# Way into the state loop of a two-layer Perceiver kernel: batches one by one, SiLU by exponential and logarithm, gates at the loop's end

## The chip, the core and the metric

The kernel runs on one core of a Trainium2 chip. The engines are TensorE (PE), VectorE (DVE), ScalarE (ACT), GpSimd (POOL) and SyncE (SP, which here only starts transfers). The metric is the device time of one execution in microseconds.

## The reference

Two layers work on `x` (4 batches of 128 tokens, 128 wide) with a context of 2048 tokens for each batch. Layer 0 is cross-attention with a strided mask (16 heads, one key in 16 for each), a state-space block and a gated MLP with quantised weights; layer 1 is a second cross-attention, self-attention and an MLP in 8 bits. Each block adds to `x` what it computes from the layer norm of `x`. The change is about the state-space block, with d_inner = 256, 16 states, a convolution of 4 taps:

```python
xi, res = jnp.split(x @ W_in, 2, axis=-1)
xc = causal_conv(xi, conv_w) + conv_b
u = jax.nn.silu(xc)
dbc = u @ W_x                       # step (8), B (16), C (16)
delta = jax.nn.softplus(dbc[..., :8] @ W_dt + b_dt)
h = exp(delta * A) * h + delta * B * u      # over 128 tokens, for each of 16 states
y = sum_n(h * C) + u * D
out = (y * jax.nn.silu(res)) @ W_out
```

## The kernel before

Every engine's program is written out in its own order, and semaphores with counts are all that joins them; nothing is scheduled by a tool. An engine takes its instructions strictly in the order of the code, so a wait holds all that is behind it on that engine.

Cross-attention (`attention(0)` on each engine) goes in steps `t` of one batch and four heads. PE computes scores (16 steps), DVE takes maxima (`neg_max`, L760), ACT exponentials (`probs`, L482), PE turns them (L1218), DVE copies them (`probs_T`, L782). The constants `INVERSE` to `TURN` say at which step the tail of batch 0 is due, four steps later that of the next one: the heads' products (`VALUES`), scaling (`SCALE`, `attn_T`, L791), projection (`PROJECT`), the addition to `x` (`ADD`, L797) with the moments (L690, L691), the reciprocal deviation on ACT (`RSTD`, `lnv` and `rstd`, L414 and L415), the normed `xn` (`NORM`, L695), its turn on PE (`TURN`, L1107) and the copy into `xn_pad` (L422). ACT also copies the keys of the next batch into `k_groups` (L430). `WEIGHTS` is the step at which DVE begins to reduce the five weights to be quantised; some steps later it has their inverse scales `w_inv` (L725), and POOL quantises three weights with three operations each (L378 to L380).

The way into the state loop of the kernel before: PE multiplies each tap's scaled `w_in` (`w_tap`) with `xn_pad` (`channels`), batches 0 and 1 together at step 17, batch 2 and 3 at the end, and also the gates' half of `w_in`. ACT applies SiLU to both, into `u` (L449) and `gate` (L456), for which it loads another table (L499). PE multiplies `u` with `w_x` into bank 6 (`dbc`). ACT copies the step's 8 rows (`dt_low`, L536) and the 96 rows of B and C (`bc_parts`, L537) and loads the first table again (L538). B and C are held three times, as bfloat16 parts that add up to float32; DVE makes the two lower parts (L874, L875). PE multiplies with `w_dt`, fills its time with 16 products of ones (`keep_warm`), ACT computes log(1 + exp(-|.|)) (L542 to L546), DVE adds max(., 0) to it (`delta`, L885) and multiplies with `u` (`du`, L889).

The loop has 32 rounds `k` (16 states `n`, two halves `hf`): PE spreads a row of B and C over the partitions (`spread`, banks 0 and 1 for B, bank 2 for C), ACT copies C (`c_sb`, L552) and computes the decay (L566), DVE multiplies `drive` (L896) and scans (L912), POOL multiplies the state with C (`read`, L395, three buffers), PE adds it up in bank 6 or 7 (`y`). Then DVE multiplies with `gate` (`y2`, L917), PE with `w_out`, DVE adds to `x` (L920), and the quantised MLP begins (`normed(2, .)`, `q_abs`, `q_step`, `q_mul`). Behind the loop POOL quantises the last two weights, then adds the biases `bo1` and others (L364), for which it waits until the x of the block in question is there.

## Time and profile before

| | us |
|---|---|
| median of 2 runs | 277.08 (275.01 and 279.16) |
| the profiled execution | 275.83 |
| its span, from the first to the last instruction | 274.0 |
| PE busy | 207.8 (76%) |
| DVE busy | 204.6 (75%) |
| ACT busy | 151.6 (55%) |
| POOL busy | 74.7 (27%) |
| mean granted clock of TensorE | 0.921 of full |

All positions in the text are microseconds from the start of the span. Busy shares are means over stages that are bound by different engines. A PE matmul in float32 shows as two instructions. L numbers are lines of the kernel before.

### The profile page before, as it was taken

What the parts mean: (1) busy time and instruction counts of PE and PEld (TensorE: products, weight loads), DVE (VectorE), ACT (ScalarE), POOL (GpSimd) and SP (SyncE); (2) the same over time, 40 slices, a digit from 0 to 9 for tenths busy, and PEclk for the clock granted to TensorE, in tenths of its full rate; (3) what the DMA queues carried; (4) which work ended last, traced back from release to release, by engine and by line L of the source; (5) the groups of instructions that cost most, each with busy time, mean ns of one, the idle gap of its engine ahead of it and who ended that gap; (6) DMA issues with size and microseconds to landing.
All of it is one profiled execution on the core that took longest, in us unless ns stands there. A gap on an engine that the chain in (4) does not pass through costs nothing.

```text
span 274.0 us, 4797 instructions
## 1 busy us (share of the span) xinstructions
PE 207.8 (76%) x1561; PEld 139.6 (51%) x1561; DVE 204.6 (75%) x585; ACT 151.6 (55%) x510; POOL 74.7 (27%) x73
## 2 busy tenths in 40 slices
PE   7797897888987777777817588999986889872313
PEld 4676785777541222222313445877865879751102
DVE  5478668842399999999687775597659499975675
ACT  3685857616884555555067745323547599832520
POOL 6013000098037777777880010000010000001000
PEclk9999999999889999999986999999999799985555
DMA  7999800288800000000000050000000000000001
GB/s 222 431 401 412 342 4 2 27 93 94 91 7 1 0 0 1 0 0 2 0 1 1 0 140 13 2 0 2 0 1 2 1 4 0 0 4 0 4 0 38
DMA packets 6745, 16.06 MB, mean 59 GB/s; under 512 B 320, under 2 KB 5056, under 8 KB 5696
## 3 DMA queue, kind: packets, MB, share of 16 engines
q1 hardware_dynamic: 6720, 15.75, 20.1%
q8 instruction: 13, 0.21, 0.3%
q14 instruction: 12, 0.10, 0.1%
HBM read 13.39 MB, written 2.35 MB: 57 GB/s over the span
## 4 chain that ended last, share of the span: by engine, by line
PE 36%; DVE 23%; POOL 15%; issue 11%; ACT 10%; DMA 2%; POOLq 0%; SPq 0%; DVEq 0%; ACTq 0%
PE bank L1088 31%; POOL region L395 15%; ACT probs L482 4%; PE bank L1444 3%; DVE region L765 2%; DMA cols_sb<-cols 2%; DVE region L782 2%; DVE region L734 2%; PE bank L1218 2%; DVE neg_max L760 1%; DVE xn L695 1%; ACT k_groups L430 1%; DVE ext L1052 1%; DVE stats L690 1%; DVE ext L1053 1%
## 5 line engine op out<-in xcount | busy, mean ns | idle before, releaser
L1088 PE MATMUL bank<-region,early_sb 128*128 128x512 f32 x64 | 36.0, 645 | 12.7 <-POOL region L395 12.4
L395 POOL TENSOR_TENSOR region<-region 128x512 f32<-128x512 f32 x32 | 40.5, 1268 | 14.5 <-DVE region L912 14.5
L1088 PE MATMUL bank<-k_groups,region 128*128 128x128 f32 x256 | 35.7, 285 | 4.1 <-ACT k_groups L430 1.5
L912 DVE TENSOR_TENSOR_SCAN region<-region,bank 128x512 f32<-128x512 f32 x32 | 38.5, 1207 | 0.0
L1088 PEld LDWEIGHTS bank<-k_groups,region 128*128 128x128 f32 x256 | 31.7, 196 | 7.0 <-ACT k_groups L430 3.7
L364 POOL TENSOR_TENSOR xb<-x,rows_sb 128x512 f32<-128x512 f32 x3 | 3.8, 1263 | 102.6 <-DVE x L797 44.8
L482 ACT ACTIVATE probs<-bank,neg_max 128x128 f32<-128x128 f32 x64 | 22.6, 365 | 12.1 <-DVE neg_max L760 11.9
L482 ACT ACTIVATE probs<-region,neg_max 128x128 f32<-128x128 f32 x64 | 24.9, 390 | 6.1 <-DVE neg_max L765 5.9
L1088 PEld LDWEIGHTS bank<-region,early_sb 128*128 128x128 f32 x64 | 9.5, 188 | 34.5 <-POOL region L395 34.5
L1088 PE MATMUL bank<-ctx_T_sb,region 128*32 128x128 f32 (+1 forms) x288 | 25.0, 312 | 2.0 <-DVE v_heads L702 1.6
L414 ACT ACTIVATE lnv<-mv,eps_col 128x1 f32<-128x1 f32 x24 | 7.0, 292 | 34.2 <-DVE mv L691 34.1
L782 DVE COPY region<-bank 128x512 f32<-128x512 f32 x32 | 21.8, 682 | 3.8 <-PE bank L1218 3.8
L552 ACT ACTIVATE region<-bank 128x512 f32<-128x512 f32 x16 | 9.5, 595 | 24.2 <-POOL region L395 24.2
L1218 PE MATMUL bank<-early_sb,probs 128*128 128x128 f32 x128 | 20.2, 281 | 2.1 <-ACT probs L482 1.5
L896 DVE TENSOR_TENSOR bank<-region,bank 128x512 f32<-128x512 f32 x32 | 21.4, 672 | 0.0
L566 ACT ACTIVATE region<-region,a_neg 128x508 f32<-128x508 f32 x32 | 21.2, 708 | 0.0
L765 DVE CUSTOM_DVE_ANT_0 region<-bank,region 128x128 f32<-128x128 f32 x64 | 14.5, 282 | 6.0 <-PE bank L1088 6.0
L760 DVE TENSOR_REDUCE neg_max<-bank 128x4 f32<-128x512 f32 x16 | 11.0, 687 | 9.0 <-PE bank L1088 8.9
L1019 DVE COPY region<-bank 128x512 f32<-128x512 f32 x16 | 10.9, 685 | 8.1 <-PE bank L1444 8.1
L1088 PEld LDWEIGHTS bank<-region,ctx_sb 128*128 128x128 f32 x128 | 15.4, 192 | 2.9 <-issue 2.9
L1218 PEld LDWEIGHTS bank<-early_sb,probs 128*128 128x128 f32 x128 | 14.7, 144 | 4.2 <-ACT probs L482 2.1
L1088 PE MATMUL bank<-region,ctx_sb 128*128 128x128 f32 x128 | 15.6, 275 | 0.0
(198 smaller groups left out, 411.1 us busy)
## 6 DMA issues: line engine op xcount, KB each, us to landing
ctx_sb<-ctx SPq DMA_DIRECT2D x4, 1024.0 KB, 24.5
ctx_T_sb<-ctx_T SPq DMA_DIRECT2D x3, 1024.0 KB, 10.3
late_sb<-late SPq DMA_DIRECT2D x1, 2416.0 KB, 18.7
bias_scratch<-bias_vec SPq DMA_DIRECT2D x1, 2040.0 KB, 24.8
ctx_T_sb<-ctx_T SPq DMA_DIRECT2D x2, 512.0 KB, 5.9
region<-bias_scratch SPq DMA_DIRECT2D x1, 1024.0 KB, 5.6
early_sb<-early SPq DMA_DIRECT2D x1, 512.0 KB, 3.7
region<-taps SPq DMA_DIRECT2D x1, 512.0 KB, 19.1
```

What stands on the lines that cost most here:

```text
L395: done(pool.tensor_tensor(read[:, k % 3, :], state[:, k % 3, :], c_sb[:, n % 2, :], ALU.mult), "read")
L482: ins = act.activation(probs[:, w % 4, j, :], src[:, j, :], ACT.Exp, bias=neg_max[:, w % 4, j:j + 1], scale=1.0 if ph == 0 else -1.0, accu ...
L552: done(act.activation(c_sb[:, n % 2, :], bank[2][:, :], ACT.Copy), "c_sb")
L566: done(act.activation(dst, src, ACT.Exp, scale=a_neg[:, hf, n:n + 1]), "decay")
L760: done(dve.tensor_reduce(neg_max[:, w % 4, :], src, AX, ALU.max, negate=True), "neg_max")
L765: ins = dve.tensor_tensor_reduce(neg_biased[:, t % 3, j, :], src[:, j, :], rel_bias[:, HG * g + j, :], -1.0, HIGHEST, ALU.add, ALU.min, ne ...
L782: done(dve.tensor_copy(probs_T[:, w % (2 * NG)].rearrange("p h k -> p (h k)"), bank[3 + w % 2][:, :]), "probs_T_sb")
L896: done(dve.tensor_tensor(bank[3 + k % 3][:, :], du[:, hf, :], bank[n % 2][:, :], ALU.mult), "drive")
L912: done(dve.tensor_tensor_scan(state[:, k % 3, :], decay[:, k % NDA, :], bank[3 + k % 3][:, :], 0.0, ALU.mult, ALU.add), "state")
L1019: done(dve.tensor_copy(p2_T[:, w % 4].rearrange("p c q -> p (c q)"), bank[4 + w % 2][:, :]), "p2T_sb")
L1088: return pe.matmul(dst, lhsT, rhs, start=start, stop=stop)
L1218: ins = pe.transpose(bank[3 + w % 2][:, j * P:j * P + P], probs[:, w % 4, j, :], ident)
```

## The change

- **Steps.** `PROJECT`, `ADD`, `RSTD` and `NORM` come a step earlier, in both attentions, and DVE scales ahead of the copy of `probs_T`. `WEIGHTS` comes a step earlier. Cross-attention's loop ends at step 15, and the tails of batches 2 and 3 are written out behind it, with the state block's first work among them.
- **Convolution.** Each batch is convolved by itself (`convolve(b, hf)`, 128 columns): batch 0 at step 15, batch 1 between the tails, 2 and 3 behind. DVE adds `conv_b`, clamps at -80 (`clamped`) and writes `du` as a store for it.
- **SiLU of u.** ACT computes exp(-log(1 + exp(-x))) (`sigmoids`, three operations of 256 columns), POOL multiplies it with x for batches 0 to 2, behind its nine quantising operations, DVE for batch 3. So no table is loaded ahead of the loop.
- **State inputs.** `w_x` is applied batch by batch (`state_inputs`), `w_dt` for three batches (`FIRST`, 384 columns) and the last one. The bias is added by DVE (`biased`), the log terms come in three pieces of 384, 256 and 384 columns, and POOL makes the lower parts of `bc_parts` (`lower_parts`). `skip` is made long before. The filler products go.
- **Gates.** Their product is made at full width, 512 columns for each half, behind the addition of round 29 into banks 0 and 2, and ACT applies SiLU behind its last decay, with a table load ahead and one behind.
- **POOL.** `add_bias(3)` stands ahead of the last two weights. Stores x4 to x6 share memory with x0 to x2.

```diff
-INVERSE, INVERSE_T, VALUES, SCALE, PROJECT, ADD, RSTD, NORM, TURN = 6, 7, 8, 9, 10, 11, 11, 12, 13
+INVERSE, INVERSE_T, VALUES, SCALE, PROJECT, ADD, RSTD, NORM, TURN = 6, 7, 8, 9, 9, 10, 10, 11, 13
+STEPS = 4 * NB, NG * (NB - 1) + NORM + 1
...
-WEIGHTS = 9
+WEIGHTS = 8
...
                 quantise_weight(i)
-            pool.wait_ge(S["delta"], DH)
-            pool.wait_ge(S["u"], DH * len(SSM_GROUPS))
-            done(pool.tensor_tensor(du[:, 1, :], delta[:, 1, :], u[:, 1, :], ALU.mult), "du_rest")
+            for b in range(3):
+                pool.wait_ge(S["sig"], b + 1)
+                done(pool.tensor_tensor(u[:, :, piece(b)], du[:, :, piece(b)], sig[:, :, piece(b)], ALU.mult), "u")
+            def lower_parts(i, cols):
+                pool.wait_ge(S["bc_rest"], i + 1)
+                done(pool.tensor_copy(bc_parts[0:2 * BC, cols], bc_rest[0:2 * BC, cols]), "bc_parts")
+                pool.wait_ge(S["bc_parts"], 2 * i + 1)
+                link(pool.tensor_tensor(bc_rest[0:BC, cols], bc_rest[0:BC, cols], bc_parts[0:BC, cols], ALU.subtract))
+                done(pool.tensor_copy(bc_parts[0:BC, cols], bc_rest[0:BC, cols]), "bc_parts")
+            lower_parts(0, slice(0, FIRST))
+            lower_parts(1, slice(FIRST, T))
...
+            add_bias(3, "bo1")
             for i in (3, 4):
                 quantise_weight(i)
-            add_bias(3, "bo1")
             add_bias(4, "b_proj")
...
+            def sigmoids(i):
+                act.wait_ge(S["xc"], i + 1)
+                link(act.activation(sig[:, :, piece(i)], du[:, :, piece(i)], ACT.Exp, scale=-1.0))
+                link(act.activation(sig[:, :, piece(i)], sig[:, :, piece(i)], ACT.Ln, bias=1.0))
+                done(act.activation(sig[:, :, piece(i)], sig[:, :, piece(i)], ACT.Exp, scale=-1.0), "sig")
+            def high_parts(i, at, cols):
...
+                act.wait_ge(S["dt_sb"], i + 1)
+                n = cols.stop - cols.start
+                done(act.activation(bc_parts[:, cols], bank[at][0:3 * BC, 0:n], ACT.Copy), "bc_hi")
+            def log_terms(i, hfs, cols):
+                act.wait_ge(S["dt_sum"], i + 1)
+                link(act.activation(sp[:, hfs, cols], delta[:, hfs, cols], ACT.Abs))
+                link(act.activation(sp[:, hfs, cols], sp[:, hfs, cols], ACT.Exp, scale=-1.0))
+                done(act.activation(sp[:, hfs, cols], sp[:, hfs, cols], ACT.Ln, bias=1.0), "sp_exp")
...
             done(act.activation(a_rates, a_rates, ACT.Copy, scale=-1.0), "a_neg")
             attention(0)
-            channel_inputs(0)
-            channel_inputs(1)
-            gates(0)
-            gates(1)
-            channel_inputs(2)
-            gates(2)
-            for hf in range(DH):
-                done(act.activation(skip[:, hf, :], ident, ACT.Copy, scale=C("d_skip", hf)), "skip")
-            act.wait_ge(S["dbc_ps"], 1)
-            done(act.activation(dt_low[96:96 + DTR, :], bank[6][96:96 + DTR, :], ACT.Copy), "dt_sb")
-            done(act.activation(bc_parts[:, :], bank[6][0:3 * BC, :], ACT.Copy), "bc_hi")
-            act.preload_act_table_set("natural_log_exp_and_others")
-            for hf in range(DH):
-                act.wait_ge(S["dt_ps"], hf + 1)
-                done(act.activation(sp[:, hf, 0, :], bank[4 + hf][:, :], ACT.Abs, bias=C("b_dt", hf)), "sp_abs")
-            for hf in range(DH):
-                act.wait_ge(S["sp_abs"], hf + 1)
-                link(act.activation(sp[:, hf, 2, :], sp[:, hf, 0, :], ACT.Exp, scale=-1.0))
-                done(act.activation(sp[:, hf, 1, :], sp[:, hf, 2, :], ACT.Ln, bias=1.0), "sp_exp")
+            copy_xn_T(1, 1)
+            heads_out(2)
+            sigmoids(0)
+            rsqrt_var(1, 2)
+            heads_out(3)
+            rsqrt_var(1, 3)
+            for b in range(1, NB):
+                sigmoids(b)
+            high_parts(0, 3, slice(0, FIRST))
+            log_terms(0, slice(0, 1), slice(0, FIRST))
+            high_parts(1, 4, slice(FIRST, T))
+            log_terms(1, slice(0, DH), slice(FIRST, T))
+            log_terms(2, slice(1, 2), slice(0, FIRST))
             def copy_c(n):
                 act.wait_ge(S["c_ps"], n + 1)
...
                 if k == 0:
                     copy_c(0)
+            act.preload_act_table_set("silu_and_others")
+            for hf in range(DH):
+                act.wait_ge(S["gates_ps"], hf + 1)
+                done(act.activation(gate[:, hf, :], bank[2 * hf][:, :], ACT.Silu), "gate_sb")
+            act.preload_act_table_set("natural_log_exp_and_others")
             for b in range(NB):
...
+            def clamped(b):
+                dve.wait_ge(S["conv_ps"], DH * (b + 1))
+                for hf in range(DH):
+                    ins = dve.tensor_scalar(du[:, hf, piece(b)], conv_at(b, hf), C("conv_b", hf), LEAST, ALU.add, ALU.max)
+                done(ins, "xc")
...
+            def stepped(i, hfs, cols):
+                dve.wait_ge(S["sp_exp"], i + 1)
+                dve.wait_ge(S["dt_sum"], i + 1)
+                done(dve.scalar_tensor_tensor(delta[:, hfs, cols], delta[:, hfs, cols], 0.0, sp[:, hfs, cols],
+                                              ALU.max, ALU.add), "delta")
+                dve.wait_ge(S["delta"], i + 1)
+            turned_probs(4 * NB - 2)
+            clamped(0)
+            scaled(2)
+            turned_probs(4 * NB - 1)
+            inverse(3)
+            added(0, 2)
+            inverse_turned(3)
+            normed(1, 2)
+            scaled(3)
+            clamped(1)
+            added(0, 3)
+            turned_x(2)
+            normed(1, 3)
+            turned_x(3)
+            clamped(2)
+            clamped(3)
+            low_rank(0, 3, slice(0, FIRST))
+            dve.wait_ge(S["sig"], 4)
+            dve.wait_ge(S["xc"], 4)
+            done(dve.tensor_tensor(u[:, :, piece(3)], du[:, :, piece(3)], sig[:, :, piece(3)], ALU.mult), "u_last")
+            biased(0, 0, slice(0, 1), slice(0, FIRST))
+            remainder(0, 3, slice(0, FIRST))
+            low_rank(1, 4, slice(FIRST, T))
+            remainder(1, 4, slice(FIRST, T))
+            biased(1, 1, slice(0, DH), slice(FIRST, T))
+            stepped(0, slice(0, 1), slice(0, FIRST))
+            dve.wait_ge(S["u"], 3)
+            done(dve.tensor_tensor(du[:, 0, 0:FIRST], delta[:, 0, 0:FIRST], u[:, 0, 0:FIRST], ALU.mult), "du")
+            biased(2, 5, slice(1, 2), slice(0, FIRST))
+            stepped(1, slice(0, DH), slice(FIRST, T))
+            dve.wait_ge(S["u_last"], 1)
+            done(dve.tensor_tensor(du[:, :, FIRST:T], delta[:, :, FIRST:T], u[:, :, FIRST:T], ALU.mult), "du")
...
-            steps_of(0)
-            steps_of(1)
-            dve.wait_ge(S["du"], 1)
+            dve.wait_ge(S["du"], 2)
             drive(0)
+            stepped(2, slice(1, 2), slice(0, FIRST))
+            done(dve.tensor_tensor(du[:, 1, 0:FIRST], delta[:, 1, 0:FIRST], u[:, 1, 0:FIRST], ALU.mult), "du")
...
+            def convolve(b, hf):
+                pe.wait_ge(S["xnT_sb"], NB + b + 1)
                 pe.wait_ge(S["w_tap"], CONV)
-                conv_bank, col = conv_at[part]
+                if b == 0:
+                    pe.wait_ge(S["w_scaled"], 1)
...
-            for part in (0, 1, "gates"):
-                channels(2, part)
-            for i, (b0, b1, _, _) in enumerate(SSM_GROUPS):
-                cols = slice(b0 * P, b1 * P)
-                for hf in range(DH):
-                    pe.wait_ge(S["u"], DH * i + hf + 1)
-                    ins = mm(bank[6][0:DBC, cols], L("w_x")[:, hf * DBC:(hf + 1) * DBC], u[:, hf, cols],
-                             hf == 0, hf == DH - 1)
-            done(ins, "dbc_ps")
+            turn_probs(4 * NB - 2)
+            turn_xn(1, 1, 1)
+            heads(0, 2)
+            turn_probs(4 * NB - 1)
+            project(0, 2)
+            convolve(1, 0)
+            turn_inverse(0, 3)
+            heads(0, 3)
+            convolve(1, 1)
+            project(0, 3)
+            turn_xn(1, 1, 2)
+            convolve(2, 0)
+            convolve(2, 1)
+            turn_xn(1, 1, 3)
+            pe.wait_ge(S["u"], 1)
+            state_inputs(0, bank[3][0:DBC, 0:P])
+            convolve(3, 0)
+            convolve(3, 1)
+            pe.wait_ge(S["u"], 2)
+            state_inputs(1, bank[3][0:DBC, P:2 * P])
+            pe.wait_ge(S["u"], 3)
+            done(state_inputs(2, bank[3][0:DBC, 2 * P:FIRST]), "dbc_ps")
             pe.wait_ge(S["dt_sb"], 1)
-            for hf in range(DH):
-                done(mm(bank[4 + hf][:, :], L("w_dt")[96:96 + DTR, hf * P:hf * P + P], dt_low[96:96 + DTR, :]), "dt_ps")
-            keep_warm(FILLS["bc_parts"], 7)
-            pe.wait_ge(S["bc_parts"], 2)
-            pe.wait_ge(S["consts"], 2)
+            done(step_sizes(0, slice(0, FIRST), bank[0][:, 0:FIRST]), "dt_ps")
+            pe.wait_ge(S["u_last"], 1)
+            done(state_inputs(3, bank[4][0:DBC, 0:P]), "dbc_ps")
+            pe.wait_ge(S["dt_sb"], 2)
+            step_sizes(0, slice(FIRST, T), bank[1][:, 0:P])
+            done(step_sizes(1, slice(FIRST, T), bank[1][:, P:2 * P]), "dt_ps")
+            done(step_sizes(1, slice(0, FIRST), bank[5][:, 0:FIRST]), "dt_ps")
+            pe.wait_ge(S["bc_parts"], 4)
+            pe.wait_ge(S["consts"], 4)
...
                 done(mm(bank[6 + hf][:, :], ident, read[:, k % 3, :], False, n == NS - 1), "y")
+                if k == NS * DH - 3:
+                    pe.wait_ge(S["drive"], NS * DH - 2)
+                    gates(0)
+                    pe.wait_ge(S["c_sb"], NS)
+                    gates(1)
...
```

Where the change moves instructions, engine by engine (before, then changed). ACT at steps 10 and 11 of cross-attention; `lnv` and `rstd` are batch 0's, `k_groups` the keys of batch 3.

```order
L482 ACTIVATE probs,row_sum<-bank,neg_max 128x128 [waits s_probs_T_ps,s_neg_max]
L482 ACTIVATE probs,row_sum<-bank,neg_max 128x128 x3
L430 ACTIVATE k_groups<-bank,cols_sb 32x128 [waits s_k_pads,s_kv_ps]
L430 ACTIVATE k_groups<-bank,cols_sb 32x128 x3
L482 ACTIVATE probs,row_sum<-bank,neg_max 128x128 [waits s_probs_T_ps,s_neg_max]
L482 ACTIVATE probs,row_sum<-bank,neg_max 128x128 x3
L438 ACTIVATE v_T<-bank,cols_sb 128x128 [waits s_kv_ps]
L414 ACTIVATE lnv<-mv,eps_col 128x1 [waits s_ln_mv]
L415 ACTIVATE rstd<-lnv 128x1 [waits s_act_step]
```

The same place now:

```order
L508 ACTIVATE probs,row_sum<-bank,neg_max 128x128 [waits s_probs_T_ps,s_neg_max]
L508 ACTIVATE probs,row_sum<-bank,neg_max 128x128 x3
L434 ACTIVATE lnv<-mv,eps_col 128x1 [waits s_ln_mv]
L435 ACTIVATE rstd<-lnv 128x1 [waits s_act_step]
L450 ACTIVATE k_groups<-bank,cols_sb 32x128 [waits s_k_pads,s_kv_ps]
L450 ACTIVATE k_groups<-bank,cols_sb 32x128 x3
L508 ACTIVATE probs,row_sum<-bank,neg_max 128x128 [waits s_probs_T_ps,s_neg_max]
L508 ACTIVATE probs,row_sum<-bank,neg_max 128x128 x3
```

The pair for `rstd` stood behind `v_T`, and stands now ahead of `k_groups`. PE on the way in, at the last convolutions: `region` alone is `w_tap` with `xn_pad`, which was a part of `region` before; 104 rows are `w_x`, those that wait for `s_dt_sb` are `w_dt`.

```order
L1088 MATMUL bank<-region 128x128 x3
L1088 MATMUL bank<-region 128x128 [waits s_w_tap,s_xnT_sb]
L1088 MATMUL bank<-region 128x128 x3
L1088 MATMUL bank<-region,late_sb 128x128 [waits s_xnT_sb]
L1088 MATMUL bank<-region,late_sb 128x128
L1088 MATMUL bank<-region,late_sb 104x256 [waits s_u] x2
L1088 MATMUL bank<-region,late_sb 104x128 [waits s_u] x4
L1088 MATMUL bank<-region,late_sb 128x512 [waits s_dt_sb]
L1088 MATMUL bank<-region,late_sb 128x512
```

PE now, from behind the convolution of batch 2 on:

```order
L1172 MATMUL bank<-xn_pad,region 128x128 x3
L1190 MATMUL bank<-early_sb,xn 128x128 [waits s_xnT_sb,s_xn]
L1172 MATMUL bank<-region,late_sb 104x128 [waits s_u]
L1172 MATMUL bank<-region,late_sb 104x128
L1172 MATMUL bank<-xn_pad,region 128x128 [waits s_xc,s_w_tap,s_xnT_sb]
L1172 MATMUL bank<-xn_pad,region 128x128 x3
L1172 MATMUL bank<-xn_pad,region 128x128 [waits s_xc,s_w_tap,s_xnT_sb]
L1172 MATMUL bank<-xn_pad,region 128x128 x3
```

Before, all batches are convolved ahead of every `w_x`. Now the first `w_x`, which waits for `u`, stands ahead of the convolution of batch 3. PE at the loop's end: `s_read` marks the additions of rounds, `xn_pad,late_sb` the gates, `s_y2` the output.

```order
L1088 MATMUL bank<-bc_parts,one_hot_b 128x512 [waits s_drive]
L1088 MATMUL bank<-bc_parts,one_hot_b 128x512 [waits s_c_sb]
L1088 MATMUL bank<-region,early_sb 128x512 [waits s_read] x6
L1088 MATMUL bank<-late_sb,region 128x128 [waits s_y2]
L1088 MATMUL bank<-late_sb,region 128x128 x3
```

The same place now:

```order
L1172 MATMUL bank<-bc_parts,one_hot_b 128x512 [waits s_drive]
L1172 MATMUL bank<-bc_parts,one_hot_b 128x512 [waits s_c_sb]
L1172 MATMUL bank<-region,early_sb 128x512 [waits s_read] x4
L1172 MATMUL bank<-xn_pad,late_sb 128x512 [waits s_drive]
L1172 MATMUL bank<-xn_pad,late_sb 128x512 [waits s_c_sb]
L1172 MATMUL bank<-region,early_sb 128x512 [waits s_read] x2
L1172 MATMUL bank<-late_sb,region 128x128 [waits s_y2]
```

Six additions stood in a row; now the two products of the gates stand between the fourth and the last two.

## Rows read from the trace of the kernel before

**Rows 1.** The windows by stage; busy us of each engine, in brackets its instructions.
```profile
55.00:79.20 24.20, 21.48 (x148) 16.11 (x146) 10.74 (x25) 15.07 (x34) 12.97 (x10) 0.93 0.71 80
79.20:134.90 55.70, 42.71 (x94) 12.27 (x93) 54.18 (x63) 27.05 (x46) 41.21 (x34) 1.00 0.00 1
```

**Rows 2.** The timeline of PE in the way in; start, us, instruction, [idle before].
```profile
65.24 0.33 PE L1107 MATMUL bank<-early_sb,xn 128*128 128x128 f32 x1 [0.58 <-DVE xn L695]
65.41 3.74 PE L1088 MATMUL bank<-region 128*128 128x128 f32 x32
68.98 2.35 PE L1088 MATMUL bank<-region,late_sb 128*128 128x128 f32 x16
```

**Rows 3.** The timeline of ACT in the way in.
```profile
64.80 1.28 ACT L499 ACT_TABLE_LOAD   x1
...
72.59 1.28 ACT L538 ACT_TABLE_LOAD   x1
73.89 1.26 ACT L542 ACTIVATE region<-bank,cols_sb 128x512 f32<-128x512 f32 x2
```

**Rows 4.** The timeline of DVE ahead of the first scan.
```profile
76.43 0.69 DVE L885 TENSOR_TENSOR region<-region 128x512 f32<-128x512 f32 x1
...
79.22 1.22 DVE L912 TENSOR_TENSOR_SCAN region<-region,bank 128x512 f32<-128x512 f32 x1
```

**Rows 5.** The timeline of ACT at steps 10 to 12 of cross-attention.
```profile
40.63 1.46 ACT L430 ACTIVATE k_groups<-bank,cols_sb 32x128 f32<-32x128 f32 x4
...
43.75 0.31 ACT L414 ACTIVATE lnv<-mv,eps_col 128x1 f32<-128x1 f32 x1
44.09 0.20 ACT L415 ACTIVATE rstd<-lnv 128x1 f32<-128x1 f32 x1
```

**Rows 6.** The timeline of DVE at step 11, and the maxima of steps 14 and 15.
```profile
42.13 0.28 DVE L797 TENSOR_TENSOR x<-bank,xb 128x128 f32<-128x128 f32 x1
...
42.77 0.18 DVE L691 BATCH_NORM_AGGREGATE mv<-stats 128x2 f32<-128x6 f32 x1
...
49.79 0.69 DVE L760 TENSOR_REDUCE neg_max<-bank 128x4 f32<-128x512 f32 x1 [0.84 <-PE bank L1088]
...
52.32 0.69 DVE L760 TENSOR_REDUCE neg_max<-bank 128x4 f32<-128x512 f32 x1
```

**Rows 7.** The timeline of PE, the scores of step 12.
```profile
42.14 1.16 PE L1088 MATMUL bank<-k_groups,region 128*128 128x128 f32 x8 [0.89 <-ACT k_groups L430]
```

**Rows 8.** The timeline of POOL: tap products, first and last of nine rounding operations.
```profile
24.89 2.78 POOL L371 TENSOR_TENSOR region<-late_sb,region 128x256 f32<-128x256 f32 x4 [6.06 <-DMA region<-taps]
...
54.92 0.69 POOL L378 TENSOR_SCALAR w_tmp<-late_sb,w_inv 128x512 f32<-128x512 f32 x1 [27.25 <-DVE w_inv L725]
...
66.50 1.49 POOL L380 TENSOR_SCALAR wq_w_downT<-w_tmp 128x512 bf16<-128x512 f32 x1
```

**Rows 9.** The timeline of PE at the loop's end.
```profile
131.97 1.13 PE L1088 MATMUL bank<-region,early_sb 128*128 128x512 f32 x2 [0.57 <-POOL region L395]
133.68 2.35 PE L1088 MATMUL bank<-region,early_sb 128*128 128x512 f32 x4 [0.58 <-POOL region L395]
```

**Rows 10.** The timeline of DVE behind the loop and at the end of the third block.
```profile
141.30 0.69 DVE L695 TENSOR_SCALAR xn<-x,mv,rstd 128x128 f32<-128x128 f32 x1
...
160.19 1.29 DVE L695 TENSOR_SCALAR xn<-x,mv,rstd 128x128 f32<-128x128 f32 x2
```

**Rows 11.** The timeline of POOL at the same two places.
```profile
141.99 1.49 POOL L380 TENSOR_SCALAR wq_w2T<-w_tmp 128x512 bf16<-128x512 f32 x1
...
159.88 1.26 POOL L364 TENSOR_TENSOR xb<-x,rows_sb 128x512 f32<-128x512 f32 x1 [16.40 <-DVE x L978]
```

**Rows 12.** A window ahead of the loop (PEclk is the granted clock).
```profile
74.00:76.00 2.00, 2.00 (x10) 1.34 (x10) 1.93 (x4) 1.97 (x4) 0.00 (x0) 0.50 0.62 77
```

**Rows 13.** The timeline of PE, heads of batches 2 and 3 of self-attention.
```profile
240.23 1.08 PE L1088 MATMUL bank<-region,v_heads 128*32 128x128 f32 x32
...
244.26 1.92 PE L1088 MATMUL bank<-region,v_heads 128*32 128x128 f32 x32 [0.37 <-DVE x L797]
```

294 lines of the change are left out of this document (152 added, 142 removed).

## The prediction

> **What bounds the kernel now.** I read the windows by stage first: the way into the state loop (55.0 to 79.2 us) takes 24.2 us in which no engine is full; in the loop (79.2 to 134.9) DVE is busy for 54.18 of 55.70 us [rows 1]. Then the timelines of the way in, engine by engine. PE convolves the last two batches in one piece from 65.41 and has multiplied by `w_x` at 71.33 [rows 2]. ACT loads a table at 64.80 and again at 72.59, 1.28 us each, and takes 0.63 us for an operation of 512 columns (1.26 for the two at 73.89) [rows 3]. DVE's first scan starts at 79.22 [rows 4]. From there the loop has a fixed pace: PE's additions into `y` start at 131.97 and 133.68, 1.71 us apart, each lasting 1.13 and waiting 0.57 for POOL [rows 9]. The change leaves that pace alone, so it is worth what it moves the first scan, plus what it adds behind the last product. It leaves five marks, which I take in order of time.
>
> **1. Steps 10 to 12 of cross-attention: +1.2 us.** The addition of batch 0 moves from step 11 to 10, and with it ACT's logarithm and exponential for `rstd`, which now stand ahead of the 1.46 us of `k_groups` for batch 3 instead of behind the probabilities of step 11. Before, `k_groups` starts at 40.63 and the pair takes 0.54 (43.75 to 44.29) [rows 5]; PE's scores of step 12 wait 0.89 for exactly that `k_groups` and start at 42.14 [rows 7]. Now ACT waits there for `mv`. The addition follows the copy of `probs_T`, at about 40.45, and `mv` is there 0.82 later (42.13 to 42.95) [rows 6], at 41.27; plus 0.54, `k_groups` starts at 41.85, 1.2 us late, and PE with it. Bounds: 0, if later slack takes it all back (the scale now stands before a copy, which gives PE 0.6 back at step 13), to 1.5, since the weight sums now stand ahead of the scores of step 14.
>
> What matters of it is when POOL gets `w_inv`. The weight sums move a step forward, 2.5 us (DVE's maxima at 49.79 and 52.32) [rows 6]; less the 1.2, less 0.3 that I allow for their new place, POOL starts 1.0 earlier than its 54.92 [rows 8].
>
> **2. The way in: first scan +1.2 us in all.** POOL rounds three weights first, from 54.92 to 67.99, 13.07 us [rows 8]; now 53.9 to 67.0. Only then does it multiply `u` for batch 0: 0.73 us by the products of taps (2.78 for four of 256 columns) [rows 8], done at 67.8. PE comes to that wait at about 65.5: before, it turned the last `xn` at 65.24 [rows 2]; now that `xn` is due a step earlier, but item 1's 1.2 us and the convolutions put ahead of it (0.112 us a pass: 3.57 us from 65.41 to 68.98 for 32 [rows 2]) take this back, so I leave it there. So PE stands 2.3 us, and behind it stands the convolution of batch 3, which doesn't need `u`. From there:
> - PE: `w_x` 0.45, convolution of batch 3 16 x 0.112 + 0.15 = 1.94: 70.2.
> - DVE clamps 0.5; ACT's three operations of 256 columns 0.44 each; DVE multiplies 0.45: 72.55.
> - PE `w_x` of batch 3, 0.6: 73.15. In the kernel before the same point is 71.33.
> - ACT starts the log terms of 384 columns at 73.15: 3 x 0.55 (scaled from 0.63 for 512), then the bfloat16 copy 0.35: 75.2.
> - DVE: remainder and bias 0.75: 75.95. It then does `delta`, `du` and the bias of the second half, 0.5 + 0.55 + 0.55: 77.5, beside ACT's middle log terms (3 x 0.44, done at 77.3).
> - ACT: last log terms, 3 x 0.55: 79.2. DVE: `delta` and `du` of 384 columns (0.69 for 512 [rows 4]), 0.6 each: first scan at 80.4.
> Before it was 79.22: +1.2. The stretch behind the last `w_x` shrinks from 7.9 to 7.25 us although a load of 1.28 is gone from it, since nine short operations in three rounds of waits replace six long ones, and ACT, DVE and PE hand over eleven times. POOL's lower parts of `bc_parts` (0.35 to 1.1 us an operation by rows 8 and the sizes, six of them from 73.6) end at 78.2 at the latest and are covered by those log terms, with a slack of about 1 us. The rest of the convolutions fall in PE's gaps and cost nothing.
> Bounds: POOL not late (all quick) gives back the 2.3 us and the scan stands at 78.1, with item 1 absorbed as well 77; hand-overs 0.1 us slower each than I counted give 82.
>
> **3. The loop's end: +1.3 us.** Before, the last two additions run from 133.68 with 0.58 of waiting ahead of them [rows 9]. Now two `gates` products of 512 columns stand behind the addition started at 131.97. At the rate of additions, 1.09 each, the next starts at 131.97 + 3 x 1.09 = 135.24, +1.56; at the convolutions' 0.112 for a pass of 128 columns, 0.9 for eight of them [rows 2], at +1.2. I take 1.3. ACT's two SiLU (0.63 each) and the table loads (1.28 each [rows 3]) lie beside PE's work; if that cover goes, `y2` waits for the second SiLU, which ends at about the same time as the addition (136.0), so up to 0.3 more.
>
> **4. Behind the loop: -0.7 us, and small change.** POOL's rounding of weights 3 and 4 moves from where it ended at 143.48 [rows 11] to behind `add_bias(3)`. At 141.30 DVE's `xn` took 0.69 us for its usual 0.35 while POOL was at work (from 141.99 with its last operation) [rows 10, 11]; I read 0.7 lost over the chain of short operations to `q_mul` (this one 0.34, three like it the rest). At 165 us the same POOL work may give 0 to 0.5 of it back. Self-attention has its adds a step earlier: its last heads wait for an addition 0.9 earlier, but the reciprocal that stood before that addition now stands behind it: -0.15 (-0.5 to +0.5).
>
> **5. A held port: +0.5 us.** POOL's product from 159.88 (1.26 us) held two `xn` of DVE, which took 1.29 for their usual 0.67 [rows 10, 11]. In the new way in POOL works from 73.6 to 78.2 beside DVE's `delta` and `du`, on which item 2's chain rests. No row shows a DVE operation with two SBUF inputs beside POOL: 0 to 1.5 us (four operations held by 0.4), and I take 0.5.
> The Trainium skill, SBUF - State Buffer, section "SBUF: two separate sides", says that a VectorE operation with two SBUF inputs and a GpSimd one lock each other out for a whole instruction. By that rule the term would be the 1.5; rows 10 and 11 agree for the other kind of operation (`xn` has one input).
> The skill's ScalarE: Activation LUTs, section "What ACT_TABLE_LOAD costs", gives 2.66 us for a switch with its drain; by it the two loads that leave the way in would be worth 5.3 us. Here the next operation starts at 73.89, 0.02 us behind the load that began at 72.59 [rows 3], so the 1.28 decides, and the sum uses it.
>
> **Sum.** 1.2 + 1.3 - 0.7 - 0.15 + 0.5 = +2.15 us on the profiled execution's 275.83 (span 274.0): 278.0. The runs shown are 275.01 and 279.16, median 277.08, so the profiled execution lies 1.25 under the median; I stay with 278.0, 0.3% above it. About 2% (5.5 us) is what a measurement of this kernel can tell from no change.
>
> **Rivals.**
> A. *The way in opens as meant.* POOL isn't what PE waits for, ACT's wait at step 10 is absorbed, and the first scan stands at 77.0: -2.2 + 1.3 - 0.7 = -1.6, 274.2. For it: PE, DVE and ACT all have gaps from 55 to 79 [rows 1]. Against it: POOL's 13 us are in rows, and the code puts its first `u` behind them.
> B. *The port costs its full price*, and remainders and hand-overs theirs: item 5 at 1.5 and the scan at 81.5: 280.
> C. *PE enters the loop at half clock.* The sixteen filler products are gone, and PE idles some 3.4 us before its first spread. Before, the granted clock was 0.50 in 74 to 76, while PE ran those fillers [rows 12], and full in the loop [rows 1]. The heads took 1.92 us at 0.5 against 1.08 at full clock (2.4 GHz) [rows 13], a factor 1.8. Then two additions (2 x 1.96) and two spreads (2 x 0.43) are 4.8 us where the loop's period is 3.42: 1.4 us lost per period. A short spell, until about 84, is paid by three buffers of `read` and costs 0 to 1. It decides if the half clock lasts over some 14 us of loop, four periods, 5.6 us: 283.6, slower by over 2%. Against it: once the loop runs PE is busy nearly all the time, and with 42.71 us of PE work in 55.70 the clock stayed full there before [rows 1].
> D. *The change doesn't shift the work*: each convolution is held by `xc` or `xnT_sb` and ends where it ended. Then only items 3 and 4 stay: 276.3; it is inside the forecast's range.
>
> **Chances.** Forecast (with D) 0.50, A 0.25, B 0.15, C 0.10. Range 272.5 to 282.0: it holds A less its far end and the scatter of the runs, and B, and leaves out the most of C. Faster by over 2% (under 271.5) only where A goes further than its own sum, 0.06; slower by over 2% (over 282.6) from C and the end of B, 0.09; within 2% the rest, 0.85.
>
> **What would show it.** Right: ACT's `k_groups` of batch 3 near 41.85; POOL's first `u` straight behind its ninth rounding near 67.0, and PE's `w_x` released by it; first scan near 80.4; the last additions 5.6 us behind 131.97 + 1.2; DVE's `xn` behind the loop at 0.35 each. Wrong: `u` of batch 0 ready before PE asks; first scan under 78.5 or over 82; a granted clock under 1.0 beyond 85 us; PE's additions in the loop no longer 1.71 apart.

## The result, and the profile after

The changed kernel takes 284.05 us (median of 11 runs, 280.56 to 288.09) where the kernel before takes 277.42 in its company (10 runs). The ratio is 1.023, 95% interval 1.016 to 1.030: it is slower, and whether by more than 2% the interval leaves open. Some executions of every version come out slower, at a lower granted clock; the ratios leave them out and the medians do not (the median of e6 below holds one of 354.57 us). The forecast of 278.0 and its range up to 282.0 were both too low. The profiled execution took 282.09 us with a span of 280.3, against 275.83 and 274.0: 6.3 us more, to be found in the stages.

I measured four stretches between marks that both kernels have, and did the same in every later run: from A (ACT's first exponential of step 8 of cross-attention) to DVE's first scan; from the end of the last scan to PE's first transposition of `xq`; from there to ACT's first `probs` of self-attention; from there to DVE's `ext_row`. The loop (first scan to the end of the last) took 54.17 or 54.18 us in every run, and what follows `ext_row` 23.03 to 23.08. Up to A the two take the same (32.73 before, 32.71 after).

| us | A | A to first scan | last scan to xq | xq to probs | probs to ext_row | span |
|---|---|---|---|---|---|---|
| before | 32.73 | 46.49 | 11.09 | 62.35 | 44.16 | 274.0 |
| after | 32.71 | 50.13 | 10.86 | 62.42 | 46.96 | 280.3 |
| difference | 0 | +3.64 | -0.23 | +0.07 | +2.80 | +6.3 |

**The way in.** After, ACT's timeline at step 11 and POOL's and PE's on the way in; it answers to [rows 2, 5 and 8].

```profile
41.63 0.20 ACT L435 ACTIVATE rstd<-lnv 128x1 f32<-128x1 f32 x1
41.74 1.46 ACT L450 ACTIVATE k_groups<-bank,cols_sb 32x128 f32<-32x128 f32 x4
```
```profile
53.98 0.70 POOL L388 TENSOR_SCALAR w_tmp<-late_sb,w_inv 128x512 f32<-128x512 f32 x1 [25.74 <-DVE w_inv L746]
...
67.01 2.22 POOL L396 TENSOR_TENSOR region<-region 128x256 f32<-128x256 f32 x3
```
```profile
67.79 0.68 PE L1172 MATMUL bank<-region,late_sb 128*104 128x128 f32 x4 [1.56 <-POOL region L396]
...
68.31 1.17 PE L1172 MATMUL bank<-xn_pad,region 128*128 128x128 f32 x9
71.68 1.05 PE L1172 MATMUL bank<-xn_pad,region 128*128 128x128 f32 x7 [2.20 <-issue]
...
80.22 1.46 PE L1172 MATMUL bank<-bc_parts,one_hot_b 96*128 96x512 bf16 x3 [1.48 <-POOL bc_parts L404]
```

`k_groups` at 41.74, POOL's start at 53.98, its first `u` at 67.01 and PE's `w_x` at 67.79 stand within 0.11 us of the forecast. Then comes what it did not have: nine of the sixteen passes of batch 3's convolution run, and PE then idles 2.20 us before the tenth, released by nothing that the profile shows ("issue"). The kernel before has no such gap there [rows 2]. From then on everything is late, and the first scan stands at 82.84:

```profile
82.84 1.21 DVE L996 TENSOR_TENSOR_SCAN region<-region,bank 128x512 f32<-128x512 f32 x1
```

**The clock.** Windows of the way in after (length, busy time of PE, PEld, DVE, ACT, POOL with instructions, granted clock, DMA share, GB/s); they answer to [rows 12].

```profile
74.00:76.00 2.00, 1.59 (x6) 0.77 (x6) 1.42 (x4) 1.20 (x4) 0.00 (x0) 1.00 0.26 37
76.00:78.00 2.00, 1.34 (x6) 0.93 (x6) 0.89 (x4) 1.59 (x4) 1.51 (x3) 0.79 0.00 0
78.00:80.00 2.00, 0.74 (x2) 0.00 (x0) 1.97 (x6) 1.25 (x3) 1.85 (x4) 0.50 0.00 0
...
86.00:88.00 2.00, 2.00 (x6) 0.76 (x4) 2.00 (x4) 0.20 (x1) 1.27 (x1) 0.65 0.00 0
```

The half clock (1.2 GHz) lasts from 77.2 to 87.4 us, where the kernel before had it from 73.7 to 77.1. It reaches into the loop, but the loop is no longer for it (54.17 us). DVE's chain from its copy of the step rows (73.64 here) to the first scan takes 9.20 us, and takes the same in e2 and in e7, whose half clock begins at 78.3 and 73.4.

**The loop's end.** PE after, to be held against [rows 9]: the products of `gates` stand behind the addition of 135.59, and the last two additions follow at 138.27.

```profile
135.59 1.12 PE L1172 MATMUL bank<-region,early_sb 128*128 128x512 f32 x2 [0.57 <-POOL region L415]
136.56 1.88 PE L1172 MATMUL bank<-xn_pad,late_sb 128*128 128x512 f32 x4
138.27 1.88 PE L1172 MATMUL bank<-region,early_sb 128*128 128x512 f32 x4
140.15 2.05 PE L1172 MATMUL bank<-late_sb,region 128*128 128x128 f32 x16
```

Behind the loop DVE's `xn` are at their usual time, where [rows 10] has 0.69 for the third:

```profile
144.48 0.57 DVE L716 TENSOR_SCALAR xn<-x,mv,rstd 128x128 f32<-128x128 f32 x2
...
145.42 0.34 DVE L716 TENSOR_SCALAR xn<-x,mv,rstd 128x128 f32<-128x128 f32 x1
```

**Self-attention.** One block of four steps on PE, before and after, from the projection of one batch to that of the next. Before:

```profile
229.16 0.49 PE L1088 MATMUL bank<-late_sb,attn_T 128*128 128x128 f32 x2
...
230.81 0.27 PE L1235 MATMUL bank<-early_sb,inv_sum 128*16 128x128 f32 x1
...
236.93 0.49 PE L1088 MATMUL bank<-late_sb,attn_T 128*128 128x128 f32 x2
```
After:
```profile
232.17 0.49 PE L1172 MATMUL bank<-late_sb,attn_T 128*128 128x128 f32 x2 [0.96 <-DVE attn_T L774]
...
236.07 0.28 PE L1297 MATMUL bank<-early_sb,inv_sum 128*16 128x128 f32 x1 [0.75 <-DVE inv_sum L787]
...
241.48 0.49 PE L1172 MATMUL bank<-late_sb,attn_T 128*128 128x128 f32 x2 [0.80 <-DVE attn_T L774]
```

A block takes 7.77 us before and 9.31 after, and PE has two new waits in it: for DVE's scale (0.96, 0.80) and for DVE's reciprocal (0.75). The next block takes 6.36 and 7.30. Where PE stands, the next scores are late, and ACT waits for their maxima. Who waited for whom from 210 to 250 us (us in total, times, longest), after and before:

```profile
ACT probs L508 <- DVE neg_max L819: 8.6, 7, 2.9
```
```profile
ACT probs L482 <- DVE neg_max L765: 3.6, 3, 2.9
```

The two windows lie at different places of the stage. Over the whole of it, from ACT's first `probs` to `ext_row`, the wait is 8.6 after and 5.9 before, and these 2.7 us are nearly all of the 2.80.

### The profile page after: what moved, and what is told of

Same layout as the page of the kernel before. It is cut to its first block and busy times, and to the rows that moved or that the text cites. A ratio compares the mean times of both kernels' runs of the same rounds, so it can differ in the third digit from the quotient of the medians.

```text
span 280.3 us, 4830 instructions
## 1 busy us (share of the span) xinstructions
PE 207.9 (74%) x1561; PEld 138.7 (49%) x1561; DVE 208.6 (74%) x601; ACT 154.5 (55%) x516; POOL 79.2 (28%) x81
## 5 line engine op out<-in xcount | busy, mean ns | idle before, releaser
L1172 PE MATMUL bank<-region,early_sb 128*128 128x512 f32 x64 | 35.2, 636 | 10.5 <-POOL region L415 10.5
L374 POOL TENSOR_TENSOR xb<-x,rows_sb 128x512 f32<-128x512 f32 x2 | 2.5, 1263 | 72.5 <-DVE x L780 47.6
## 6 DMA issues: line engine op xcount, KB each, us to landing
bias_scratch<-bias_vec SPq DMA_DIRECT2D x1, 2040.0 KB, 24.8
```

Source lines behind the costliest of these rows:

```text
L1172: return pe.matmul(dst, lhsT, rhs, start=start, stop=stop)
```

## The experiments

Two theories carry nearly the whole difference. S: the steps of self-attention (projection in the scale's own step, addition one step earlier and ahead of the reciprocal) cost the 2.8 us. F: the 2.2 us without a releaser are a fetch of PE's program that lies behind the transfer `bias_scratch<-bias_vec`. F came from the queues. In the changed kernel, stretches 47 to 69 and 69 to 71 us (queue and kind: packets, MB, share of 16 engines):

```profile
q1 hardware_dynamic: 1539, 1.57, 64.4%
q14 instruction: 1, 0.01, 0.1%
...
q1 hardware_dynamic: 180, 0.18, 81.6%
q8 instruction: 1, 0.02, 3.0%
```

Queue q8 moves instructions in 13 packets of 16 KB over the whole span. It has none from 47 to 69 us, while q1 carries the transfer (50.8 to 75.6, DMA share 0.84 from 54 to 74); the next begins at 69.28 and lasts 0.96, and PE goes on at 71.68. In the kernel before the same packet begins at 67.44, and PE, which was then convolving [rows 2], shows no gap.

**e1, the steps of self-attention undone.** For self-attention alone:

```diff
...
+PROJECT, ADD, RSTD, NORM = (9, 10), (10, 11), (10, 11), (11, 12)
...
+                    if ph == 1 and due(t, SCALE) is not None:
+                        scaled(ph * NB + due(t, SCALE))
```


> The changed kernel with the steps of self-attention (projection 10, addition and rstd 11, xn 12, scale behind the copy of probs_T) as in the kernel before; cross-attention keeps the new ones. Theory S (self-attention lost 2.8 us because PE now waits for the scale in its own step and for the reciprocal behind the addition): span 280.3 - 2.8 = 277.5, PE's two waits of 0.96 and 0.75 us per block shrink to 0.3 and under, and the way in stays as it is, with its stall of 2.2 us. Rival (the self-attention is slower for something it takes over from the way in, as the clock or a fetch of the program): span stays at 280.

Measured: span 277.4, run 279.17; the four executions took 279.17, 279.20, 284.18 and 284.64 (median 281.69). Probs to ext_row 42.58 instead of 46.96; in its middle blocks PE waits neither for the scale nor for the reciprocal; the stall is still there, 2.20 us behind the same pass. The first scan is 1.5 us later than in the changed kernel (A to first scan 51.64), because this execution's half clock began at 72.7 already, inside the chain of the way in. So S gives back 4.4 us in this pair; what of that is clock, e2 and e3 show. S holds; the rival, that the stage takes its loss over from the way in, falls, since this way in is even longer.

**e2, the transfer later.**

```diff
             sp_.wait_ge(S["bias_sb"], 1)
+            sp_.wait_ge(S["state"], 2)
```


> The changed kernel with SP's transfer bias_scratch<-bias_vec (2040 KB, 24.8 us) held until the second scan of the state loop. Theory F (PE stands 2.2 us in the convolution of batch 3 because a fetch of its program lies behind this transfer on the queues): the fetch of PE's instructions that starts at 69.28 comes some 8 to 10 us earlier, the stall goes, first scan at 82.84 - 2.2 = 80.6, span 278.1. Rival P (the fetch belongs to the place in the program, and starts when PE gets there): stall and span as they are, 2.2 and 280.3. Second rival (the transfer then disturbs the loop): stall gone, but POOL's or DVE's period in the loop over 1.71 us.

PE in e2, the same three rows as above:

```profile
69.48 0.68 PE L1173 MATMUL bank<-region,late_sb 128*104 128x128 f32 x4 [1.53 <-POOL region L397]
70.00 1.95 PE L1173 MATMUL bank<-xn_pad,region 128*128 128x128 f32 x16
71.79 1.04 PE L1173 MATMUL bank<-region,late_sb 128*104 128x128 f32 x8
```
Its queues from 58 to 60 us:
```profile
q8 instruction: 1, 0.02, 3.0%
```

The fetch comes at 58.85, ten us earlier; the sixteen passes run in one piece of 1.95 us (the forecast had 1.94), and A to first scan falls from 50.13 to 47.63: 2.5 us. All of it lies at the stall: 2.20 of standing, and two pieces of 1.17 and 1.05 where one takes 1.95. The loop takes 54.17 with the transfer beside it. F holds against both rivals, and e3 and e9 below, which carry the same line, repeat it: 12.59 from `w_x` to the first scan, 12.58 in e2, 15.05 in the changed kernel. The times do not show the gain. The median is 282.07 and the ratio 1.022 (1.018 to 1.027), where the changed kernel has 1.023. The profiled span is 279.7, since this execution reached A 1.7 us later (34.43) and lost 1.5 between xq and probs to one more spell of half clock (156.8 to 160.2). Nothing in the edit reaches A. The spell is in e3, e5, e8 and e9 too, not in e4, e6 and e7, which carry the same line; why is open.

**e3, both.**

> Both edits together. If theories S and F hold and the two are independent: 280.3 - 2.8 - 2.2 = 275.3 of span, 277 us of time against 282.1 of the profiled run of the changed kernel; the same as the kernel before within 1 us. If only one holds: 277.5 or 278.1 of span.

278.18 us, span 275.7, ratio 1.008 (1.004 to 1.012). Probs to ext_row is 42.54, A to first scan 48.75 with a spell of half clock at 43.2 in cross-attention that e2 has not. The ratio falls from 1.023 to 1.008 and the span by 4.6 us, with 1.1 lost to that spell; each stage gains what it gained alone, so the two causes are independent. Between e2 and e3, whose clocks are alike in self-attention, the steps are worth 45.66 - 42.54 = 3.1 us. The other 1.3 of e1's 4.4 are the clock.

**e4, the kernel before with the late transfer.** The same line.

> The kernel before with the same hold of bias_scratch<-bias_vec until the second scan. Theory F: its fetch of the same block starts at 67.44 and PE passes the place without a stall, so the fetch comes earlier and the time stays, within 0.3 us. Rival (the transfer slows more on the way in than this one fetch, ACT, DVE or PE operations): the first scan comes 0.5 us or more before 79.22.

275.09 us, ratio 0.9955 (0.992 to 0.999). Its fetch comes in the stretch from 58 to 60 us, and A to first scan is 46.65 (46.49 before), `w_x` to the first scan 9.79 in both: the transfer slowed nothing else on the way in. The kernel before escaped the stall: its fetch had come in time. The ratio is 0.45% under 1, more than the 0.3 us expected. Of the stages only probs to ext_row is shorter (42.30 for 44.16), by its clock; whether the edit itself gains anything stays open.

**e5, item 1 undone (on e3).**

```diff
-PROJECT, ADD, RSTD, NORM = (9, 10), (10, 11), (10, 11), (11, 12)
+PROJECT, ADD, RSTD, NORM = (9, 10), (10, 11), (11, 11), (12, 12)
...
+            normed(1, 1)
```


> e3_steps_and_bias with item 1 undone alone: in cross-attention ACT's logarithm and exponential for rstd stand behind the k_groups of batch 3 (step 11) and the xn of batches 0 and 1 a step later. My reading of the changed kernel (its k_groups start at 41.74 instead of 40.63 and nothing takes that back): k_groups at 40.6, first scan 1.1 us earlier than in e3 where the clock is alike, time 1.1 us under e3. Rival (POOL's 13 us of rounding or its first u take it back): first scan as in e3.

278.22 us, ratio 1.010 (1.003 to 1.017): no gain over e3. `k_groups` follows A by 7.71 us instead of 9.02, so the edit does its work there. Half of it arrives further on: the last `probs` stand 22.17 behind A for 22.82, POOL's first rounding 20.62 for 21.27, and its first `u` is ready 34.38 behind A for 35.00 (e2). PE's first `w_x` has only 0.13 of it, 34.92 for 35.05, and here it does not wait for POOL, whose `u` has been ready since 68.69. A spell of half clock (65.8 to 69.2) makes the convolution ahead of it last 3.68 us, where it takes 2.05 in the changed kernel:

```profile
65.61 3.68 PE L1177 MATMUL bank<-xn_pad,region 128*128 128x128 f32 x16 [1.29 <-DVE xn_pad L907]
69.07 0.32 PE L1195 MATMUL bank<-early_sb,xn 128*128 128x128 f32 x1
69.23 0.60 PE L1177 MATMUL bank<-region,late_sb 128*104 128x128 f32 x4
```

So this run can't settle the rival. What it shows is that the 1.3 us at `k_groups` are 0.6 at POOL; in the changed kernel's order, where `w_x` follows POOL's `u`, they would be worth about 0.6 at the first scan (an estimate from these two numbers).

**e6, POOL's first `u` ahead of its third weight (on e3).**

```diff
             for i in range(3):
                 quantise_weight(i)
-            for b in range(3):
+                if i == 1:
+                    pool.wait_ge(S["sig"], 1)
+                    done(pool.tensor_tensor(u[:, :, piece(0)], du[:, :, piece(0)], sig[:, :, piece(0)], ALU.mult), "u")
+            for b in range(1, 3):
```


> e3_steps_and_bias with POOL's product u of batch 0 ahead of its third weight instead of behind it. Theory W (PE's 1.53 us of waiting for it lie on the chain to the first scan): the wait goes, from PE's first w_x to the first scan 12.6 us stay, first scan and span 1.5 us earlier than in e3. Rival (the chain then runs into POOL's later products: u of batches 1 and 2 come 0.7 us later, behind the third weight, and the lower parts of bc_parts are what spread waits for): 0 to 0.5 us earlier.

278.82 us, ratio 1.012 (1.005 to 1.018). The way in is held against e2, whose clock there is like this one's, and not against e3 with its spell at 43.2. A to first scan is 46.49, in e2 47.63: 1.14 us, less than the 1.5 expected. PE's wait for POOL's first `u` is gone and `w_x` comes 1.69 earlier, but `w_x` to the first scan grows from 12.58 to 13.13. That growth lies between `w_x` and DVE's copy of the step rows (3.94 for 3.38), where PE's third `w_x` now waits for POOL's last `u` (71.14, 0.17 us, 3.22 behind the first for 2.74 in e2). The half clock from 75.4 has no part in it: behind that copy the chain takes 9.19, in e2 9.20. 46.49 is what the kernel before has. The median shows nothing of it: the profiled execution lost 2 us ahead of A to a half clock at 7.1 and 1.5 in self-attention, whose clock fell at 246.1. Theory W holds in the stage, with 1.1 us; the rival takes 0.55 of it back by POOL's later `u`.

**e7, e5 and e6 together.**

> e3 with both edits, of e5 and e6. If both are worth what the trace says and are independent: 2.6 us under e3, 275.5 us of time, 1 to 1.5 under the kernel before and level with e4 (the kernel before with the late transfer). If PE's wait only moves (POOL is ready no earlier while PE comes 1.1 earlier): 1.5 under e3.

276.22 us, ratio 1.006 (1.002 to 1.010), where e3 has 1.008: 2.0 us apart by the medians, 0.2% by the ratios. PE meets no wait in front of `w_x`, as in e6:

```profile
65.97 0.27 PE L1198 MATMUL bank<-early_sb,xn 128*128 128x128 f32 x1
66.08 0.60 PE L1180 MATMUL bank<-region,late_sb 128*104 128x128 f32 x4
66.62 2.05 PE L1180 MATMUL bank<-xn_pad,region 128*128 128x128 f32 x16
```

A to first scan is 46.43, 0.06 under e6. Expected were 2.6 us, of which 1.1 for item 1. That doesn't say what item 1 alone costs: the same edit puts the `xn` of batch 1 ahead of the next to last copy of `probs_T`, and DVE waits 1.21 us there for its `rstd`. PE's convolution of batch 2 waits for `xn_pad` in both (1.28 and 1.29 us).

**e8, item 4 alone on e4**: `add_bias(3)` ahead of the rounding of weights 3 and 4.

> The kernel before with the late transfer (as e4) and item 4 alone: add_bias(3) ahead of the rounding of weights 3 and 4 on POOL. By item 4 DVE's xn behind the loop take 0.35 us each and the first xq comes 0.7 us earlier, at 165 us up to 0.5 comes back: time 0.3 to 0.8 us under e4. The changed kernel's own trace has 0.85 there and gives back 0.07. Rival (those 0.85 us are of another part of the change): as e4.

275.77 us, ratio 0.997 (0.991 to 1.003): the runs don't tell it from e4. The stage does: last scan to xq 10.23, in e4 11.10. DVE's third `xn` is 0.34 where e4 has 0.69:

```profile
142.71 0.42 DVE L929 TENSOR_REDUCE q_abs<-xn 128x2 f32<-128x256 f32 x1
143.04 0.34 DVE L696 TENSOR_SCALAR xn<-x,mv,rstd 128x128 f32<-128x128 f32 x1
```

This execution took 276.66 us, longer than the median, but its clock in this stage is that of e4 (half from 143.8 and 144.4), and the changed kernel's `xn` has the same 0.34. So item 4 is worth 0.87 us. What comes back at 165 is hidden in this run by a half clock at 154.0; the changed kernel has 0.07 there.

**e9, of the steps of self-attention only the projection and scale** (on e2: the additions as before).

```diff
+PROJECT, ADD, RSTD, NORM = (9, 9), (10, 11), (10, 11), (11, 12)
```


> The changed kernel with the late transfer (as e2); in self-attention addition, rstd and xn stand a step later as before, but the scale ahead of the copy of probs_T and the projection in the scale's own step stay. It splits the 3.1 us that the new steps cost (first probs of self-attention to ext_row: 45.66 us in e2, 42.54 in e3). If PE's wait for the scale carries it: 45 us or more; if the reciprocal behind the addition does: 43 or less; if each has its 0.9 and 0.75 us wait per block: about 44.3.

279.0 us, ratio 1.009 (1.005 to 1.012). Probs to ext_row 43.81, between e3's 42.54 and e2's 45.66: the projection in the scale's step costs 1.3 us of the 3.1, the addition (with `rstd` and `xn`) a step earlier and ahead of the reciprocal 1.8. Neither carries it alone.

**e10, the gates' products apart (on e7).**

```diff
-                if k == NS * DH - 3:
+                if k == NS * DH - 4:
                     pe.wait_ge(S["drive"], NS * DH - 2)
                     gates(0)
+                if k == NS * DH - 3:
                     pe.wait_ge(S["c_sb"], NS)
                     gates(1)
```


> e7_keys_u with the two gates products one after addition 28 and one after addition 29, each into the 0.57 us that PE waits there, instead of both after addition 29. If PE is what ends last at the loop's end (its last additions start at 134.64 in e7, 133.68 in the kernel before): the last scan to the first xq falls from 10.85 us to 10.2, time 0.6 us under e7. Rival (y2 waits for ACT's second SiLU): no gain, 10.85.

274.51 us (4 executions), ratio 0.988 (0.980 to 0.996), 1.7 us under e7 by the medians and 1.8% by the ratios. The stage shows 0.6 us of it (last scan to xq 10.26, in e7 10.85). The profiled executions differ by 2.0 in span; 1.6 lie in self-attention, where the last fall of the clock is at 247.4 against 244.0; so I count 0.6 for the edit. PE at the loop's end:

```profile
131.26 1.02 PE L1180 MATMUL bank<-xn_pad,late_sb 128*128 128x512 f32 x2
132.12 1.02 PE L1180 MATMUL bank<-region,early_sb 128*128 128x512 f32 x2
132.98 1.02 PE L1180 MATMUL bank<-xn_pad,late_sb 128*128 128x512 f32 x2
133.84 2.22 PE L1180 MATMUL bank<-region,early_sb 128*128 128x512 f32 x4
```

PE has no wait left here, and the last additions start at 133.84 instead of 134.64. With item 4 in both, e8 has 10.23: the gates at the loop's end now cost 0.03 us, in the changed kernel 0.63.

**e11, fillers on the way in (on e7)**: `keep_warm(4, 7)` ahead of each wait for `dt_sb`, `keep_warm(10, 7)` ahead of that for `bc_parts`.

> e7_keys_u with 18 filler products of 256 columns into bank 7 in PE's waits of the way in (4, 4 and 10), as the kernel before had 16. In e7 the clock falls at 73.4, on the way in, for 10.2 us. Theory C (the half clock there costs: PE's w_dt and spread take 2.22 and 1.46 us): the spell comes later or is shorter, and w_x to the first scan falls from 13.13 to 12.6. Rival (those products are covered by ACT's and DVE's operations, or the fillers themselves delay spread): 13.1 or more.

277.23 us, ratio 0.998 (0.993 to 1.002). Windows of e11:

```profile
74.00:76.00 2.00, 2.00 (x9) 0.92 (x8) 1.75 (x6) 1.07 (x5) 1.85 (x4) 0.55 0.00 0
76.00:78.00 2.00, 2.00 (x8) 0.78 (x6) 1.85 (x5) 1.67 (x4) 0.64 (x2) 0.60 0.00 0
78.00:80.00 2.00, 0.60 (x3) 0.40 (x3) 1.91 (x4) 2.00 (x5) 0.00 (x0) 1.00 0.01 4
```

The half clock is over at 78, in e7 it lasts to 84, and `w_x` to the first scan is 13.14 against 13.13. DVE's chain from the copy of the step rows to the first scan takes 9.21 (9.19 in e7). The half clock costs nothing where it lies in e7; the rival holds.

**e12, e10 and e11 together.**

> e10 and e11 together: if both hold, 1.1 us under e7 (276.2), so 275.1: 0.3% under the kernel before and level with e4; if neither holds, 276.2.

275.35 us, ratio 0.989 (0.980 to 0.997): level with e10. A to first scan is 46.97; here the half clock came in spite of the fillers, from 75.0 on, as long as in e7, and the fillers at that clock stand ahead of `spread`, for which DVE now waits 0.78 us. e10 is the version to keep: 1.2% under the kernel before, against 0.45% for e4. How much of the lead of e10 over e4 is the change's own can't be said, since their intervals overlap.

## Why the prediction was wrong

**Item 1, +1.2.** Right in size where it was put (41.74 for 41.85), and the forecast that POOL starts 1.0 earlier held too (53.98 for 53.9). How much of it reaches the first scan no run settles: 0.06 in e7 against e6, with a new wait of DVE in the same edit, and about 0.6 by POOL's times in e5, both inside its bounds of 0 to 1.5. I let it reach the way in through PE's arrival at 65.5 (66.23 measured), and there it hardly counts, since PE waits for POOL.

**Item 2, first scan +1.2.** Without the stall it is right: 47.63 - 46.49 = +1.14 (e2). Its first half is the wait for POOL's nine roundings, 2.3 expected, 1.56 measured; taking it away gives 1.14 back in all (e6). The hand-overs behind it were counted right: 67.8 to 80.4 is 12.6 us, and e2 has 12.58. The failed step is the line "convolution of batch 3 16 x 0.112 + 0.15 = 1.94: 70.2". The passes take 1.95, but by theory F PE had no instructions for the tenth of them. That the order of PE's work also moves the point at which its program must have arrived was in no term and no bound: +2.5 us. (The bound of 82 was also added up wrong: eleven hand-overs of 0.1 on 80.4 give 81.5; the scan came at 82.84. The steps that lead to 41.85 and to 72.55 add up to 41.81 and 72.47.)

**Item 3, +1.3.** The right mechanism with too large a size: 0.63 (10.86 in the changed kernel, 10.23 in e8). PE's last additions come 138.27 - (133.68 + 3.62) = 0.97 us later, as the two products take 1.71 us together and fill a wait of 0.58; I had put the first of the three starts at 1.09 (0.97 measured) and each product between 0.9 and 1.09 (0.86 measured). The sign "5.6 us behind" didn't follow from this sum, which gives 3.0 to the last start; 2.68 was measured. Of the 0.97 another 0.3 is gained back since DVE's two `y2` now follow each other without the wait that lay between them.

**Item 4.** The moved rounding gives 0.87 (e8) for the 0.7 forecast, and costs 0.07 at 165 us. The failed step is "self-attention -0.15 (-0.5 to +0.5)", measured +2.80. I followed the addition and the reciprocal on DVE, and asked what DVE's order does to DVE. The one that pays is PE: it takes its work in order, the projection now comes in the step in which DVE makes its input, and the turned reciprocal stands in front of the next scores. Both waits are in the changed order of PE, one row ahead of the scores. The sizes are e2 against e3: 3.1 us, 1.3 for the projection and 1.8 for the rest (e9). In cross-attention the steps cost as well (A to the last `probs` 22.82 for 21.36), and there POOL's rounding, which PE waits for, still begins 0.9 earlier (21.27 behind A for 22.19); in self-attention nothing covers them.

**Item 5, +0.5.** Nothing in the changed kernel. DVE's operations of two inputs take the same beside POOL and alone there, 0.54 at 78.41 and 0.56 for the same shape at 81.77, when POOL is done. It is POOL that pays: its cast of 64 x 128 takes 0.77, where one three times as long took 0.49 (profile of the changed kernel):

```profile
76.35 0.49 POOL L401 CAST bc_parts<-region 64x384 bf16<-64x384 f32 x1 [7.12 <-DVE region L922]
...
78.34 0.77 POOL L401 CAST bc_parts<-region 64x128 bf16<-64x128 f32 x1
78.41 0.54 DVE L938 SCALAR_TENSOR_TENSOR region<-region 128x384 f32<-128x384 f32 x1
...
81.77 0.56 DVE L938 SCALAR_TENSOR_TENSOR region<-region 128x384 f32<-128x384 f32 x1
```

By the rule of the Trainium skill (SBUF - State Buffer, "SBUF: two separate sides") the two engines lock each other out; I had charged that to DVE. This trace shows POOL held and no DVE operation. In e5, where the same operations meet a little differently, it is the other way round: the same cast takes 0.29 (so here it was held by 0.48), and DVE's two take 0.59 and 0.67 for their 0.54 and 0.56. In the changed kernel POOL's lower parts are ready at 80.17 and `spread` follows at 80.22, and DVE's `drive` takes it at 80.94 behind work of its own.

**The rivals.** A (the way in opens) has its condition in e6 and e7, where PE doesn't wait for POOL. The first scan then stands 46.49 and 46.43 behind A, level with the kernel before's 46.49, where A had it 2.2 earlier: even without POOL's delay and the stall this way in gains nothing, which is what D said. In the changed kernel itself D does not hold, its scan is 3.64 later. B was not it: neither the port nor the hand-overs cost more. C named the half clock, which came and reached to 87 us, past the 85 that I had given as a sign of being wrong; the loop took 54.17 us all the same, and its additions kept their 1.71. It costs where it falls into the way in early: in e1, from 72.7 on, `w_x` to the first scan took 16.58 against 15.05. The time beyond the range's end came about by two things that no rival held.

**Sum by measured terms**, against the kernel before's span: way in 1.1 and stall 2.5, gates 0.63, item 4 -0.87 + 0.07, self-attention 2.8: 6.3 us, as the spans have it. Without the two that I missed it is +1.0, where the forecast had +2.15.

**Open.** That the stall is the fetch follows from e1 to e4 (it goes when q8's packet comes earlier, and stays when it does not). Each time the transfer was moved, never the fetch alone, so that the transfer held PE in another way is not excluded by a run; against it speaks the kernel before, whose PE ran beside the same transfer without a gap. Why the packet waits behind the transfer, in its queue or at the engines, wasn't tried. The profile doesn't say whose instructions q8 carries; I take them for PE's, as 13 pieces and PE's stop fit.
